# A mixture-of-experts stage that writes its result by slots

## The chip, the cores and the metric

The kernel runs on one core of a Trainium2 chip. Its time is the device time of one launch in microseconds; three launches of the kernel before gave a median of 1982.43 us (1979.96 to 1985.38). The core has five engines with queues of their own: TensorE (PE), VectorE (DVE), ScalarE (ACT), GpSimd (POOL) and SyncE (SP), which here only issues DMAs. Engines wait for each other and for DMAs on semaphores.

## The reference

Two transformer layers over x (2 sequences of 1024 tokens, 256 wide): self-attention, attention to a context of 77 rows, and experts, each added to x. The change is in the last step, the experts of layer 1: every token goes to the one of 8 experts that its router likes best, and the expert's output is scaled by the router's probability (the gate).

```python
def _L1_ffn_ref(x, Wr, br, W1, b1, W2, b2):
    xt = x.reshape(-1, Hd)
    probs = jax.nn.softmax(xt @ Wr + br, axis=-1)
    gate = jnp.max(probs, axis=-1)
    idx = jnp.argmax(probs, axis=-1)
    h1 = jnp.maximum(jnp.einsum('th,ehf->etf', xt, W1) + b1[:, None, :], 0.0)
    ye = jnp.einsum('etf,efh->eth', h1, W2) + b2[:, None, :]
    ...
    y = jnp.einsum('te,eth->th', onehot, ye) * gate[:, None]
...
x = x + _L1_ffn_ref(_layernorm(x, axis=-1), L1_ffn_Wr, ...)
```

## The kernel before

Everything on chip lies in one SBUF tensor, `arena`, and one PSUM tensor of eight banks, `banks`; the profile's rows name only these. Tokens are held as T = 16 tiles of 128 rows: `x` is the running sum (the residual), `h` its normalized rows, `hT` those turned over. The work is written out by hand, engine by engine, in program order; each dependence is a semaphore.

`moe(block, 1, ...)` (from L2066) does the last step. **Routing**: VectorE works out for each token its slot, that is, its place in an order sorted by expert in which each expert begins on a tile of its own; NS = 23 tiles of 128 slots hold any split of 2048 tokens over 8 experts. The chain ends with `posi` (L2244, the slot of each token, as integers) and `eid` (L2251, the expert of each tile). `gate` (L2209) is the gate per token. **Sorting**: POOL sends the 16 tiles of `h` to the scratch tensor `sorted` (`xs_dram`) by 16 indirect DMAs, each row to its slot (L2259). Slots that no token has keep the zeros that `prepare` wrote there at the start (L218). **Expert loop**: SP loads sorted tiles into four buffers `xs` (L2311). For tile t TensorE turns it (`turn`, L2349), multiplies it by W1 of its expert (`hidden`, L2360, with the bias in L2363), turns the result (`turn_hidden`, L2372) and multiplies by W2 (`output`, L2387, bias L2388). ScalarE copies the turned tile (L2409), applies relu (L2414, `h1`) and copies the output to `yb` (L2419); VectorE copies the turned hidden rows (L2433, `h1T`). One step of TensorE's program is turn_hidden(t), turn(t+2), hidden(t+1), output(t). TensorE, ScalarE, VectorE and SP go through the 23 tiles with a loop of four tiles a pass and written-out steps around it. The weights of experts 0 to 4 are loaded while the routing runs, those of 5 to 7 between the tile loads (`load_expert`, 2 MB an expert); POOL waits for each expert's two loads and then counts up `_experts`, on which `hidden` waits. **Back to tokens**: SP stores each `yb` to the scratch tensor `expert_out` (`ys_dram`, L2316). POOL waits for all 23 stores and then gathers the rows of each token tile by `posi` (L2272, 16 indirect DMAs, four buffers `yg`); VectorE computes x + gate * y for each (L2442) and SP stores the tile to the result, `decoded` (L2480).

SP's queue is served in order: a DMA that waits for a semaphore holds back all that stand behind it. The same is true of POOL's.

Of the kernel before, what the change touches and what calls it, by code (L numbers as in the profile page):

```python
# [21 lines left out]
P = 128  # L22
# [70 lines left out]
def build(nc, a, out):  # L93
    ctx = ExitStack()
    with ctx:
        sems = {}
        KEPT = ("const", "w_in", "w1_in", "xw_in", "kblk", "xv", "wr", "xs_clear", "x_in", "out", "e0_x", "ln3_st")
# [18 lines left out]
        ys_dram = scratch("expert_out", [NS * P, D])  # L116
# [62 lines left out]
        def prepare(block):  # L179

            R.at = SIZE - ZW - P
# [4 lines left out]
            def _(sp):  # L186
# [29 lines left out]
                for n0 in range(0, NS * D, ZW):  # L216
                    w = min(ZW, NS * D - n0)
                    sp.dma_start(rows[:, n0:n0 + w], zero_tile[:, 0:w]).then_inc(sem("xs_clear"), 16)  # L218


            @block.gpsimd
            def _(pool):
                pool.memset(zero_tile, 0.0).then_inc(sem("zeroed"), 1)
# [579 lines left out]
        def attention(block, l, causal):  # L803
# [64 lines left out]
            def _(sp):  # L868
# [12 lines left out]
                if l == 0:  # L881

                    sp.wait_ge(sem("xv"), 2 * B)
                    sp.dma_start(w_qkv[1][:, 0:KD, :], a["L1_attn_qkv_w"].rearrange("(k p) n -> p k n", p=P)).then_inc(sem("w1_in"), 16)
                    sp.dma_start(w_qkv[1][:, 2, :], a["L1_attn_qkv_b"].partition_broadcast(P)).then_inc(sem("w1_in"), 16)

# [1179 lines left out]
        def moe(block, l, free_sem, free_val):  # L2066
# [12 lines left out]
            m1, gate, posf = R.f32(T), R.f32(T), R.f32(T)  # L2079
# [12 lines left out]
            yb = [R.f32(D) for _ in range(NTB)]  # L2092
            NY = 4
            yg = [R.f32(D) for _ in range(NY)]
# [79 lines left out]
            def _(dve):  # L2174
# [34 lines left out]
                link(dve.reciprocal(gate, m1))  # L2209
# [44 lines left out]
            def _(pool):  # L2254
# [7 lines left out]
                if big:  # L2262
                    for e in range(E):

                        pool.wait_ge(sem(f"{s}_w{e}"), 2 * 16)
                        pool.nop().then_inc(sem(s + "_experts"), 1)
                for r in range(NTB):
                    pool.wait_ge(sem(f"{s}_yst{r}"), 16 * len(range(r, NS, NTB)))
                for t in range(T):
                    if t >= NY:  # L2270
                        pool.wait_ge(sem(s + "_x"), t - NY + 1)
                    pool.indirect_dma_start(  # L2272
                        out=yg[t % NY], out_offset=None, in_=ys_dram,
                        in_offset=bass.IndirectOffsetOnAxis(ap=posi[:, t:t + 1], axis=0)).then_inc(sem(f"{s}_yg{t % NY}"), 16)

# [29 lines left out]
            def _(sp):  # L2305
# [7 lines left out]
                def store(t, r):  # L2313
                    if big:
                        sp.wait_ge(sem(s + "_yb"), t + 1)
                        sp.dma_start(tile_rows(ys_dram, t), yb[r]).then_inc(sem(f"{s}_yst{r}"), 16)  # L2316


                AHEAD = NTB + 1
                for t in range(AHEAD):  # L2320
                    load(t, t % NTB)
                    if big and t == NTB - 1:
                        for e in range(EARLY, E):
                            load_expert(sp, e)
                for t in range(NTB):
                    load(t + AHEAD, (t + AHEAD) % NTB)
                    store(t, t)
                with sp.Fori(1, (NS - AHEAD) // NTB) as i:
                    for r in range(NTB):
                        load(i * NTB + r + AHEAD, (r + AHEAD) % NTB)  # L2330
                        store(i * NTB + r, r)
                for t in range((NS - AHEAD) // NTB * NTB, NS):
                    if t + AHEAD < NS:
                        load(t + AHEAD, (t + AHEAD) % NTB)
                    store(t, t % NTB)
# [66 lines left out]
            def _(act):  # L2402
                def step(t, r):
                    if inside(t + 2):
                        o = (r + 2) % NTB
                        act.wait_ge(sem(s + "_tp"), t + 3)
                        if late(t + 3 - NTB):
                            act.wait_ge(sem(s + ("_h1p" if big else "_y")), t + 3 - NTB)
                        act.copy(xsT[o], PS[:, TBANK[o], 0:KD * P].rearrange("p (k n) -> p k n", k=KD)).then_inc(sem(s + "_xT"), 1)  # L2409
                    if big and inside(t + 1):  # L2410
# [4 lines left out]
                    if big and inside(t):  # L2415
                        act.wait_ge(sem(s + "_y"), t + 1)
                        if late(t - NTB + 1):
                            act.wait_ge(sem(f"{s}_yst{r}"), (t - r) * (16 // NTB))
                        act.copy(yb[r], PS[:, YBANK[r], 0:D]).then_inc(sem(s + "_yb"), 1)  # L2419
                    if not big and inside(t):  # L2420

                        act.wait_ge(sem(s + "_yb"), t + 1)
                        act.dma_start(tile_rows(ys_dram, t), yb[r]).then_inc(sem(f"{s}_yst{r}"), 16)
                each(act, step)

            @block.vector
            def _(dve):
                def step(t, r):
                    if big and inside(t):
                        dve.wait_ge(sem(s + "_h1tp"), t + 1)  # L2430
                        if late(t):
                            dve.wait_ge(sem(s + "_y"), t)
                        dve.tensor_copy(h1T.rearrange("p (a k) n -> p a (k n)", a=2), PS[:, 4:6, :]).then_inc(sem(s + "_h1T"), 1)  # L2433
                    if not big and inside(t):
                        dve.wait_ge(sem(s + "_y"), t + 1)
# [64 lines left out]
```

## Time and profile before

| | us |
|---|---|
| median of three runs | 1982.43 (1979.96 to 1985.38) |
| the profiled execution | 1987.05 |
| its span, first to last instruction | 1985.3 |
| TensorE busy in the span | 1579.4 (80%) |
| VectorE, ScalarE, POOL busy | 1255.1, 934.1, 482.1 |
| mean granted clock of TensorE | 0.878 |

Busy time is an average over stages with different limits, so what matters is which engine has no gaps in the stage in question. In the profile's rows PE is the matmuls, PEld the weight loads beside them, SPq and POOLq the DMA queues of SP and POOL, and "idle before <-" names what ended an engine's wait. The granted clock is 1.00 at 2.4 GHz and 0.50 at 1.2 GHz.

### The profile page before, as it was taken

How to read it: one execution, taken by the hardware profiler on the slowest of the kernel's cores; microseconds unless marked ns; L12 is line 12 of the kernel's file. 1: busy time of each engine (PE TensorE's matmuls, PEld its weight loads, DVE VectorE, ACT ScalarE, POOL GpSimd, SP SyncE). 2: the span in 40 equal slices, each digit the busy share in tenths (PEclk: the TensorE clock that was granted, in tenths of full speed). 3: DMA queues.
4: the chain of work that ended last, by engine and by line, in shares of the span. 5: the costliest groups of instructions: out<-in, count | busy, mean ns of one | idle time of the engine just before them, and what ended most of it. 6: DMA issues, size and time to landing. Idle time of an engine off the chain costs nothing. (4 is left out here: it accounts for less than half of the span.)

```text
span 1985.3 us, 27618 instructions
## 1 busy us (share of the span) xinstructions
PE 1579.4 (80%) x8891; PEld 871.2 (44%) x8892; DVE 1255.1 (63%) x4695; ACT 934.1 (47%) x1831; POOL 482.1 (24%) x386
## 2 busy tenths in 40 slices
PE   4758999999976488889867676999987882389993
PEld 2431222222224366767656432333326761156662
DVE  6988888887407999999980356777735558401112
ACT  2731777777655445555543340666673651111110
POOL 3760000000003354455542151111111342300003
PEclk9965999999897778888878785999998995689997
DMA  6175133331010000000000059336300121741003
GB/s 196 59 203 79 21 45 44 44 45 20 25 43 1 1 1 2 1 1 1 1 1 1 6 163 170 43 44 86 44 1 1 15 41 32 254 162 33 26 24 93
DMA packets 113013, 102.91 MB, mean 52 GB/s; under 512 B 45095, under 2 KB 88171, under 8 KB 112878
## 3 DMA queue, kind: packets, MB, share of 16 engines
q1 hardware_dynamic: 111345, 97.06, 22.6%
q0 software_dynamic: 1536, 4.20, 0.7%
q8 instruction: 69, 1.13, 0.2%
q14 instruction: 63, 0.52, 0.1%
HBM read 67.61 MB, written 33.35 MB: 51 GB/s over the span
## 5 line engine op out<-in xcount | busy, mean ns | idle before, releaser
L1052 DVE TENSOR_REDUCE arena<-banks 128x2 f32<-128x1024 f32 (+1 forms) x448 | 481.2, 1108 | 149.7 <-PE banks L899 94.3
L988 ACT ACTIVATE arena<-banks 128x512 f32<-128x512 f32 (+3 forms) x896 | 439.9, 557 | 187.3 <-PE banks L938 180.6
L899 PE MATMUL banks<-arena 96*128 96x512 bf16 (+3 forms) x896 | 285.9, 396 | 50.1 <-DVE arena L1052 21.2
L938 PE MATMUL banks<-arena 98*128 98x512 bf16 (+3 forms) x896 | 272.0, 364 | 9.0 <-ACT arena L988 6.8
L950 PE MATMUL banks<-arena 128*32 128x512 f32 (+3 forms) x1792 | 220.8, 565 | 12.6 <-ACT arena L988 6.5
L1654 DVE MATCH_REPLACE8 arena<-arena 128x77 f32<-128x77 f32 x1024 | 213.9, 226 | 0.0
L899 PEld LDWEIGHTS banks<-arena 96*128 96x128 bf16 x896 | 80.6, 102 | 233.7 <-DVE arena L1052 136.9
L938 PEld LDWEIGHTS banks<-arena 98*128 98x128 bf16 x896 | 82.4, 98 | 188.0 <-ACT arena L988 124.1
L2433 DVE COPY arena<-banks 128x1024 f32<-128x1024 f32 x23 | 28.2, 1225 | 206.9 <-PE banks L2372 206.9
L1549 POOL TENSOR_SCALAR arena<-arena 128x256 f32<-128x256 f32 x32 | 39.1, 1223 | 476.2 <-DVE arena L1635 476.1
L1650 DVE MAX8 arena<-arena 128x8 f32<-128x77 f32 x1024 | 149.5, 225 | 1.4
L1343 PE MATMUL banks<-arena 128*128 128x256 f32 x512 | 121.0, 392 | 0.0
L1343 PEld LDWEIGHTS banks<-arena 128*128 128x128 f32 x512 | 97.9, 196 | 18.8 <-issue 4.6
L1016 POOL TENSOR_SCALAR_AFFINE_SELECT arena<-arena 128x512 f32<-128x512 f32 x64 | 40.7, 636 | 249.5 <-ACT arena L988 249.5
L1546 POOL TENSOR_TENSOR arena<-arena 128x1232 f32<-128x1232 f32 x32 | 72.4, 2264 | 105.2 <-DVE arena L1654 105.2
L2387 PE MATMUL banks<-arena 128*128 x368 | 85.8, 385 | 1.4 <-DVE arena L2433 1.4
L1654 DVE MATCH_VALUE_LOAD arena<-arena 128x8 f32 x1024 | 85.1, 83 | 2.7
L2360 PE MATMUL banks<-arena 128*128 x184 | 85.9, 609 | 0.5 <-ACT arena L2409 0.5
L471 PE MATMUL banks<-arena 128*128 128x128 f32 x128 | 26.4, 370 | 66.9 <-DVE arena L426 66.0
L2387 PEld LDWEIGHTS banks<-arena 128*128 128x128 f32 x368 | 67.7, 189 | 19.9 <-issue 11.0
L950 PEld LDWEIGHTS banks<-arena 128*32 128x32 f32 x1792 | 35.4, 108 | 85.0 <-ACT arena L988 60.6
L2272 POOL DMA_INDIRECT arena<-expert_out,arena x16 | 16.0, 1001 | 227.3 <-DMA expert_out<-arena 222.8
(276 smaller groups left out, 2535.2 us busy)
## 6 DMA issues: line engine op xcount, KB each, us to landing
arena<-parts SPq DMA_DIRECT2D x192, 128.0 KB, 7.3
arena<-in_L_ffn_W SPq DMA_DIRECT2D x16, 1024.0 KB, 12.2
parts<-arena SPq DMA_DIRECT2D x24, 512.0 KB, 9.1
v<-arena SPq DMA_DIRECT2D x32, 256.0 KB, 2.3
arena<-v SPq DMA_DIRECT2D x16, 512.0 KB, 11.1
arena<-sorted SPq DMA_DIRECT2D x23, 128.0 KB, 2.1
expert_out<-arena SPq DMA_DIRECT2D x23, 128.0 KB, 1.7
sorted<-arena SPq DMA_DIRECT2D x5, 512.0 KB, 7.4
```

The costliest lines, as they stand in the source:

```text
L899: mm = pe.matmul(bank[:, 0:w], qst[r][0:KS, j, i * P:(i + 1) * P], kst[r][0:KS, j, kb * BANK:kb * BANK + w], start=True, stop=not diag)
L938: pe.matmul(bank, kst[r][0:KM, j, kt * P:(kt + 1) * P], qst[r][0:KM, j, half * BANK + lo:(half + 1) * BANK], start=True, stop=True).then_i ...
L950: mm = pe.matmul(PS[SLOT * j:SLOT * (j + 1), 7, lo:BANK], vst[u % NST][:, kt, j, :], prob[:, gi % 2 * G + j, lo:BANK], start=(kt == 0), st ...
L988: act.activation(prob[:, gi % 2 * G + j, lo:BANK], PS[:, 4 + n % 3, 0:BANK - lo], ACT.Exp, scale=SCALE).then_inc(sem(s + "_exp"), 1)
L1016: pool.affine_select(out=block_, in_=block_, compare_op=ALU.is_ge, fill=0.0, base=0, pattern=[[0, G], [1, P]], channel_multiplier=-1).then ...
L1052: dve.tensor_reduce(m2[u % 2][:, 2 * pair:2 * pair + 2, i, kb], PS[:, 2 * (n % 2):2 * (n % 2) + 2, 0:w], AX.X, ALU.max).then_inc(sem(s + " ...
L1343: mm = pe.matmul(PS[:, OB, 0:D], hmT[:, n, :], WeT[:, n // KD, n % KD, :], start=False, stop=(n == 2 * E - 1))
L1546: return pool.tensor_tensor(dst, src, m8[t % 2][:, 0, :, 0:1].to_broadcast([P, NH, C]), ALU.subtract)
L1650: dve.max(m8[r][:, k, hd, :], src[:, hd, :]).then_inc(sem(s + "_m" if k == 0 else f"{s}_m{k}"), 1)
L1654: dve.match_replace(out=left[r][:, hd, :], in_to_replace=m8[r][:, k, hd, :], in_values=src[:, hd, :], imm_value=LOWEST).then_inc(sem(f"{s} ...
L2360: pe.matmul(PS[:, 2 + half, :], xsT[r][:, k, :], W1[:, bass.ds(e * (KD * F) + k * F + half * BANK, BANK)], start=(k == 0), stop=False)
L2387: pe.matmul(ps, lhs[:, k, :], W[:, bass.ds(e * (nk * D) + k * D, D)], start=(k == 0), stop=False)
```

## The change

Two more things are sorted beside the rows of `h`. A scratch tensor `sorted_rows` takes the rows of `x`, and a scratch tensor `slots` takes two 4-byte values per slot, the gate and the token's number (`kept`/`token`: gate and number side by side). Both are prepared early: `slots` is filled with the number 2048, which is no token, at the start, and `sorted_rows` gets its zeros by a copy of the still empty `sorted` at the end of layer 0's attention. POOL issues 32 more indirect DMAs behind the 16 of `h`, two per token tile. SP waits for them at one place of its queue and then loads all slots at once (`weight` and `target` are two views of them) and the first four tiles of `sorted_rows` (`xr`, four buffers). In the loop VectorE computes for each finished tile yb = weight * yb + xr, by slots (`finish`), and POOL scatters yb's rows to the result by `target`; a number over 2047 is left out by the bound. The stores to `expert_out`, the gathers by token, the multiply-adds behind them and the stores of the result are gone. `yb` has six buffers instead of four. SP, ScalarE and VectorE have their loops written out; TensorE's program is the same.

```diff
-    ys_dram = scratch("expert_out", [NS * P, D])
+    slots_dram = scratch("slots", [NS * P, 2], I32)
+    rows_dram = scratch("sorted_rows", [NS * P, D])
...
+            sp.wait_ge(sem("unused"), 1)
+            sp.dma_start(slots_dram.rearrange("(p s) a -> p (s a)", p=P), unused).then_inc(sem("slots_clear"), 16)
+            pool.iota(unused, pattern=[[0, 2 * NS]], base=B * S, channel_multiplier=0).then_inc(sem("unused"), 1)
...
+                sp.wait_ge(sem("xs_clear"), XS_CLEAR)
+                sp.dma_start(rows_dram, xs_dram).then_inc(sem("rows_clear"), 16)
...
-        m1, gate, posf = R.f32(T), R.f32(T), R.f32(T)
+        m1, posf = R.f32(T), R.f32(T)
+        kept = R.f32(2 * T)
+        gate = kept.rearrange("p (t a) -> p t a", a=2)[:, :, 0]
+        token = kept.bitcast(I32).rearrange("p (t a) -> p t a", a=2)
+        slots = R.f32(2 * NS)
+        weight = slots.rearrange("p (s a) -> p s a", a=2)
+        target = slots.bitcast(I32).rearrange("p (s a) -> p s a", a=2)
...
-        yb = [R.f32(D) for _ in range(NTB)]
-        NY = 4
-        yg = [R.f32(D) for _ in range(NY)]
+        NY, NX = 6, 4
+        yb = [R.f32(D) for _ in range(NY)]
+        xr = [R.f32(D) for _ in range(NX)]
...
-            link(dve.reciprocal(gate, m1))
+            dve.reciprocal(gate, m1).then_inc(sem(s + "_gate"), 1)
...
                 pool.indirect_dma_start(
                     out=xs_dram, out_offset=bass.IndirectOffsetOnAxis(ap=posi[:, t:t + 1], axis=0),
                     in_=h[:, t, :], in_offset=None).then_inc(sem(s + "_sc"), 16)
-            if big:
-                for e in range(E):
-                    pool.wait_ge(sem(f"{s}_w{e}"), 2 * 16)
-                    pool.nop().then_inc(sem(s + "_experts"), 1)
-            for r in range(NTB):
-                pool.wait_ge(sem(f"{s}_yst{r}"), 16 * len(range(r, NS, NTB)))
+            pool.iota(token[:, :, 1], pattern=[[P, T]], base=0, channel_multiplier=1).then_inc(sem(s + "_token"), 1)
+            pool.wait_ge(sem(s + "_token"), 1)
+            pool.wait_ge(sem(s + "_gate"), 1)
+            pool.wait_ge(sem("slots_clear"), 16)
+            pool.wait_ge(sem("rows_clear"), 16)
+            for e in range(EARLY):
+                pool.wait_ge(sem(f"{s}_w{e}"), 2 * 16)
+                pool.nop().then_inc(sem(s + "_experts"), 1)
             for t in range(T):
-                if t >= NY:
-                    pool.wait_ge(sem(s + "_x"), t - NY + 1)
                 pool.indirect_dma_start(
-                    out=yg[t % NY], out_offset=None, in_=ys_dram,
-                    in_offset=bass.IndirectOffsetOnAxis(ap=posi[:, t:t + 1], axis=0)).then_inc(sem(f"{s}_yg{t % NY}"), 16)
+                    out=rows_dram, out_offset=bass.IndirectOffsetOnAxis(ap=posi[:, t:t + 1], axis=0),
+                    in_=x[:, t, :], in_offset=None).then_inc(sem(s + "_kept"), 16)
+                pool.indirect_dma_start(
+                    out=slots_dram, out_offset=bass.IndirectOffsetOnAxis(ap=posi[:, t:t + 1], axis=0),
+                    in_=token[:, t, :], in_offset=None).then_inc(sem(s + "_kept"), 16)
+            for e in range(EARLY, E):
+                pool.wait_ge(sem(f"{s}_w{e}"), 2 * 16)
+                pool.nop().then_inc(sem(s + "_experts"), 1)
+            for t in range(NS):
+                pool.wait_ge(sem(s + "_fin"), t + 1)
+                pool.indirect_dma_start(
+                    out=out.rearrange("b n d -> (b n) d"),
+                    out_offset=bass.IndirectOffsetOnAxis(ap=target[:, t, 1:2], axis=0),
+                    in_=yb[t % NY], in_offset=None, bounds_check=B * S - 1, oob_is_err=False
+                    ).then_inc(sem(f"{s}_out{t % NY}"), 16)
+            for r in range(NY):
+                pool.wait_ge(sem(f"{s}_out{r}"), 16 * len(range(r, NS, NY)))
...
-            def store(t, r):
-                if big:
-                    sp.wait_ge(sem(s + "_yb"), t + 1)
-                    sp.dma_start(tile_rows(ys_dram, t), yb[r]).then_inc(sem(f"{s}_yst{r}"), 16)
+            def load_rows(t):
+                if t >= NX:
+                    sp.wait_ge(sem(s + "_fin"), t - NX + 1)
+                sp.dma_start(xr[t % NX], tile_rows(rows_dram, t)).then_inc(sem(f"{s}_xr{t % NX}"), 16)
-                if big and t == NTB - 1:
+                if t == NTB - 1:
-            for t in range(NTB):
-                load(t + AHEAD, (t + AHEAD) % NTB)
-                store(t, t)
-            with sp.Fori(1, (NS - AHEAD) // NTB) as i:
-                for r in range(NTB):
-                    load(i * NTB + r + AHEAD, (r + AHEAD) % NTB)
-                    store(i * NTB + r, r)
-            for t in range((NS - AHEAD) // NTB * NTB, NS):
-                if t + AHEAD < NS:
-                    load(t + AHEAD, (t + AHEAD) % NTB)
-                store(t, t % NTB)
+            for t in range(AHEAD, NS + NTB + 2):
+                if t < NS:
+                    load(t, t % NTB)
+                if t == NTB + 3:
+                    sp.wait_ge(sem(s + "_kept"), 2 * 16 * T)
+                    sp.dma_start(weight.bitcast(I32), slots_dram.rearrange("(s p) a -> p s a", p=P)).then_inc(sem(s + "_slots"), 16)
+                    for n in range(NX):
+                        load_rows(n)
+                if t >= NTB + 6:
+                    load_rows(t - NTB - 2)
...
-            def step(t, r):
+            for t in range(-2, NS):
-                    o = (r + 2) % NTB
-                    act.wait_ge(sem(s + "_tp"), t + 3)
-                    if late(t + 3 - NTB):
-                        act.wait_ge(sem(s + ("_h1p" if big else "_y")), t + 3 - NTB)
-                    act.copy(xsT[o], PS[:, TBANK[o], 0:KD * P].rearrange("p (k n) -> p k n", k=KD)).then_inc(sem(s + "_xT"), 1)
-                if big and inside(t + 1):
+                    n = t + 2
+                    act.wait_ge(sem(s + "_tp"), n + 1)
+                    if n >= NTB:
+                        act.wait_ge(sem(s + "_h1p"), n + 1 - NTB)
+                    act.copy(xsT[n % NTB], PS[:, TBANK[n % NTB], 0:KD * P].rearrange("p (k n) -> p k n", k=KD)
+                             ).then_inc(sem(s + "_xT"), 1)
+                if inside(t + 1):
-                if big and inside(t):
+                if inside(t):
-                    if late(t - NTB + 1):
-                        act.wait_ge(sem(f"{s}_yst{r}"), (t - r) * (16 // NTB))
-                    act.copy(yb[r], PS[:, YBANK[r], 0:D]).then_inc(sem(s + "_yb"), 1)
-            each(act, step)
+                    if t >= NY:
+                        act.wait_ge(sem(f"{s}_out{t % NY}"), 16 * (t // NY))
+                    act.copy(yb[t % NY], PS[:, YBANK[t % NTB], 0:D]).then_inc(sem(s + "_yb"), 1)
-            def step(t, r):
-                if big and inside(t):
-                    dve.wait_ge(sem(s + "_h1tp"), t + 1)
-                    if late(t):
-                        dve.wait_ge(sem(s + "_y"), t)
-                    dve.tensor_copy(h1T.rearrange("p (a k) n -> p a (k n)", a=2), PS[:, 4:6, :]).then_inc(sem(s + "_h1T"), 1)
-            each(dve, step)
-            for t in range(T):
-                dve.wait_ge(sem(f"{s}_yg{t % NY}"), 16 * (t // NY + 1))
-                dve.scalar_tensor_tensor(out=x[:, t, :], in0=yg[t % NY], scalar=gate[:, t:t + 1], in1=x[:, t, :],
-                                         op0=ALU.mult, op1=ALU.add).then_inc(sem(s + "_x"), 1)
-                if l == 0 and t:
-                    row_stats(dve, "ln3", t - 1, s + "_x")
-            if l == 0:
-                row_stats(dve, "ln3", T - 1, s + "_x")
+            def finish(t):
+                if t == 0:
+                    dve.wait_ge(sem(s + "_slots"), 16)
+                dve.wait_ge(sem(s + "_yb"), t + 1)
+                dve.wait_ge(sem(f"{s}_xr{t % NX}"), 16 * (t // NX + 1))
+                dve.scalar_tensor_tensor(out=yb[t % NY], in0=yb[t % NY], scalar=weight[:, t, 0:1], in1=xr[t % NX],
+                                         op0=ALU.mult, op1=ALU.add).then_inc(sem(s + "_fin"), 1)
+            done = 0
+            for t in range(NS):
+                dve.wait_ge(sem(s + "_h1tp"), t + 1)
+                if t:
+                    dve.wait_ge(sem(s + "_y"), t)
+                dve.tensor_copy(h1T.rearrange("p (a k) n -> p a (k n)", a=2), PS[:, 4:6, :]).then_inc(sem(s + "_h1T"), 1)
+                while done < min(t, 2 * (t - 5)):
+                    finish(done)
+                    done += 1
+            for t in range(done, NS):
+                finish(t)
...
-        @block.sync
-        def _(sp):
-            for t in range(T):
-                sp.wait_ge(sem("e1_x"), t + 1)
-                sp.dma_start(out[t // TB, (t % TB) * P:(t % TB + 1) * P, :], x[:, t, :]).then_inc(sem("out"), 16)
-            sp.wait_ge(sem("out"), 16 * T)
```

Three places, on the engines that wait or are waited for there. On **POOL**, from the last step of the layer-norm ahead of the routing to the end; `sorted` is the scratch tensor of h's rows, `expert_out` that of the experts' rows, `decoded` the result. Before:

```order
L2063 TENSOR_TENSOR arena<-arena 128x256 x16
L2253 UNCONDITIONAL_BRANCH
L2259 DMA sorted<-arena 2944x256 x16
L2272 DMA arena<-expert_out,arena 128x256 x16
L2465 UNCONDITIONAL_BRANCH
```

After:

```order
L2070 TENSOR_TENSOR arena<-arena 128x256 x16
L2266 UNCONDITIONAL_BRANCH
L2272 DMA sorted<-arena 2944x256 x16
L2275 IOTA arena 128x16
L2284 DMA sorted_rows<-arena 2944x256
L2287 DMA slots<-arena 2944x2
...
L2295 DMA decoded<-arena 2048x256 x23
L2484 UNCONDITIONAL_BRANCH
```

The pair of L2284 and L2287 comes 16 times; the 16 gathers have become 23 scatters, each of which waits for its own tile.

On **VectorE**, the end of the expert loop; the 128x1024 copies are h1T, the SCALAR_TENSOR_TENSOR rows the multiply-adds. Before:

```order
L2430 REGISTER_ALU
L2433 COPY arena<-banks 128x1024
L2292 REGISTER_ALU
L2292 COMPARE_AND_BRANCH
L2433 COPY arena<-banks 128x1024 x3
L2442 SCALAR_TENSOR_TENSOR arena<-arena 128x256 x16
L2465 UNCONDITIONAL_BRANCH
```

After, the first multiply-adds and the last ones:

```order
L2446 UNCONDITIONAL_BRANCH
L2461 COPY arena<-banks 128x1024 x7
L2453 SCALAR_TENSOR_TENSOR arena<-arena 128x256 x2
L2461 COPY arena<-banks 128x1024
...
L2453 SCALAR_TENSOR_TENSOR arena<-arena 128x256
L2461 COPY arena<-banks 128x1024
L2453 SCALAR_TENSOR_TENSOR arena<-arena 128x256 x2
L2484 UNCONDITIONAL_BRANCH
```

Two multiply-adds stand behind each of the copies of tiles 6 to 10, one behind each later copy, and two behind the last.

On **SP**, the start of the expert loop; `arena<-sorted` are the tile loads. Before:

```order
L2115 DMA arena<-in_L_ffn_W 128x8x256
L2311 DMA arena<-sorted 128x256 x2
L2316 DMA expert_out<-arena 128x256
L2311 DMA arena<-sorted 128x256
L2316 DMA expert_out<-arena 128x256
```

After:

```order
L2128 DMA arena<-in_L_ffn_W 128x8x256
L2337 DMA arena<-sorted 128x256 x4
L2355 DMA arena<-slots 128x23x2
L2342 DMA arena<-sorted_rows 128x256 x4
L2337 DMA arena<-sorted 128x256 x3
L2342 DMA arena<-sorted_rows 128x256
L2337 DMA arena<-sorted 128x256
```

The load of the slots, which waits for all 32 new scatters, stands between the loads of tiles 7 and 8.

## Rows read from the trace of the kernel before

**Rows 1.** Windows: us, busy us of each engine (instructions), granted clock, DMA share, GB/s.
```profile
core 0: us, PE busy (x) PEld busy (x) DVE busy (x) ACT busy (x) POOL busy (x), PEclk, DMA share, GB/s
...
1757.00:1957.00 200.00, 198.53 (x814) 123.90 (x812) 26.94 (x22) 37.24 (x65) 0.00 (x0) 1.00 0.10 31
1957.00:1985.30 28.30, 0.00 (x0) 0.00 (x0) 7.75 (x16) 0.36 (x1) 16.02 (x16) 0.55 0.52 153
```

**Rows 2.** Chain of waits, the tail: start us, us, what.
```profile
1956.74 0.23 PE banks L2388
1956.99 0.38 ACT arena L2419
1957.39 1.71 DMA expert_out<-arena
...
1959.22 0.80 issue
1960.02 0.99 POOL arena L2272
...
1979.59 3.08 DMA arena<-expert_out,arena
...
1982.70 0.48 DVE arena L2442
```

**Rows 3.** Groups by line, 1757 us to the end: busy us, mean ns, idle before.
```profile
L2433 DVE COPY arena<-banks 128x1024 f32<-128x1024 f32 x22 | 26.9, 1225 | 173.0 <-PE banks L2372 173.0
...
L2442 DVE SCALAR_TENSOR_TENSOR arena<-arena 128x256 f32<-128x256 f32 x16 | 7.8, 485 | 22.6 <-DMA arena<-expert_out,arena 22.4
```

**Rows 4.** Timeline, routing to the first experts: start us, us, what [idle before].
```profile
1716.55 0.18 DVE L2244 CAST arena<-arena 128x16 int32<-128x16 f32 x1
...
1717.03 1.23 POOL L2259 DMA_INDIRECT sorted<-arena  x1 [33.88 <-DVE arena L2244]
...
1736.28 0.96 POOL L2259 DMA_INDIRECT sorted<-arena  x1 [0.30 <-issue]
1738.71 1.78 SPq L2311 DMA_DIRECT2D arena<-sorted  x4
...
1742.45 6.48 PE L2360 MATMUL banks<-arena 128*128 x8 [0.49 <-ACT arena L2409]
...
1750.31 5.07 SPq L2311 DMA_DIRECT2D arena<-sorted  x2
```

**Rows 5.** DMA issues of the tile loads (ns) and landings, min/median/max; z stores last.
```profile
L2311 SPq DMA_DIRECT2D arena<-sorted x23: 337/352/4027, 1738.7 to 1906.2; - x23
...
DMA to landing us min/median/max: 2.0/2.1/11.7
...
DMA to landing us min/median/max: 3.0/3.0/4.1
```

**Rows 6.** Timeline of one step of the expert loop, tile 6.
```profile
1806.21 0.38 PE L2349 MATMUL banks<-arena 128*128 128x128 f32 x2
1806.41 1.23 DVE L2433 COPY arena<-banks 128x1024 f32<-128x1024 f32 x1 [7.87 <-PE banks L2372]
...
1814.48 0.37 ACT L2419 COPY arena<-banks 128x256 f32<-128x256 f32 x1 [2.85 <-PE banks L2388]
...
1815.50 1.23 DVE L2433 COPY arena<-banks 128x1024 f32<-128x1024 f32 x1 [7.87 <-PE banks L2372]
```

**Rows 7.** Windows of the scatters, and of the loads of experts 5 to 7.
```profile
1732.00:1738.00 6.00, 0.00 (x0) 0.00 (x0) 0.00 (x0) 0.00 (x0) 4.02 (x5) 0.50 0.28 100
...
1746.00:1750.00 4.00, 3.46 (x7) 1.12 (x5) 0.00 (x0) 0.50 (x1) 0.00 (x0) 0.74 1.08 380
```

**Rows 8.** Timeline: TensorE's first work, and SP in layer 0.
```profile
17.10 9.58 PE L471 MATMUL banks<-arena 128*128 128x128 f32 x32 [17.10 <-DVE arena L426]
...
26.71 0.39 SPq L284 DMA_DIRECT2D arena<-in_L_xattn_Wk  x1
...
532.41 0.46 SPq L885 DMA_DIRECT2D arena<-in_L_attn_qkv_b  x1
583.47 3.96 SPq L1182 DMA_DIRECT2D arena<-in_L_ffn_expert_w  x8
```

**Rows 9.** Timeline of POOL in the tail.
```profile
1971.49 1.13 POOL L2272 DMA_INDIRECT arena<-expert_out,arena  x1 [0.30 <-issue]
```

More of the change, by code:

```diff
@@ L96, in build @@
         sems = {}
-        KEPT = ("const", "w_in", "w1_in", "xw_in", "kblk", "xv", "wr", "xs_clear", "x_in", "out", "e0_x", "ln3_st")
+        KEPT = ("const", "w_in", "w1_in", "xw_in", "kblk", "xv", "wr", "xs_clear", "x_in", "e0_x", "ln3_st", "slots_clear", "rows_clear")
         def sem(name):
@@ L179, in prepare @@
         def prepare(block):
-            R.at = SIZE - ZW - P
+            R.at = SIZE - ZW - P - 2 * NS
+            unused = R.f32(2 * NS).bitcast(I32)
             zero_tile = R.f32(ZW)
@@ L2414, in step @@
                         act.activation(h1.rearrange("p (a n) -> p a n", a=2), PS[:, 2:4, :], ACT.Relu).then_inc(sem(s + "_h1"), 1)
-                    if big and inside(t):
+                    if inside(t):
                         act.wait_ge(sem(s + "_y"), t + 1)
-                        if late(t - NTB + 1):
-                            act.wait_ge(sem(f"{s}_yst{r}"), (t - r) * (16 // NTB))
-                        act.copy(yb[r], PS[:, YBANK[r], 0:D]).then_inc(sem(s + "_yb"), 1)
-                    if not big and inside(t):
-                        act.wait_ge(sem(s + "_yb"), t + 1)
-                        act.dma_start(tile_rows(ys_dram, t), yb[r]).then_inc(sem(f"{s}_yst{r}"), 16)
@@ L2424, in _ @@
-                each(act, step)
+                        if t >= NY:
+                            act.wait_ge(sem(f"{s}_out{t % NY}"), 16 * (t // NY))
+                        act.copy(yb[t % NY], PS[:, YBANK[t % NTB], 0:D]).then_inc(sem(s + "_yb"), 1)
             @block.vector
             def _(dve):
-                def step(t, r):
-                    if big and inside(t):
-                        dve.wait_ge(sem(s + "_h1tp"), t + 1)
-                        if late(t):
-                            dve.wait_ge(sem(s + "_y"), t)
-                        dve.tensor_copy(h1T.rearrange("p (a k) n -> p a (k n)", a=2), PS[:, 4:6, :]).then_inc(sem(s + "_h1T"), 1)
-                    if not big and inside(t):
-                        dve.wait_ge(sem(s + "_y"), t + 1)
-                        if late(t - NTB + 1):
-                            dve.wait_ge(sem(f"{s}_yst{r}"), (t - r) * (16 // NTB))
-                        dve.tensor_copy(yb[r], PS[:, YBANK[r], 0:D]).then_inc(sem(s + "_yb"), 1)
```

## The prediction

> **What bounds the kernel now.** I read the windows first, to find the stage that the change is in. From 1757 to 1957 us TensorE is busy 198.53 of 200.00 us, at a granted clock of 1.00 (the upper level, 2.4 GHz), while VectorE works 26.94, ScalarE 37.24 and POOL nothing; from 1957 to the end TensorE does nothing at all and POOL is busy for 16.02 of 28.30 us [rows 1]. So the layer-1 experts are bound by TensorE, one tile every 200/22 = 9.09 us (VectorE makes 22 copies in the 200 us), and behind them stands a tail in which only data moves. The chain of waits tells what the tail is made of [rows 2]: the last matmuls end at 1956.74 + 0.23 = 1956.97; a copy (0.38); the store of that tile to the scratch tensor (1.71); POOL's start (0.80 of issue); 16 gathers, one after another; a landing of 3.08; a multiply-add of 0.48; the last store of the result. The span ends at 1985.3, so 28.3 us lie behind the last matmul. No other stage is touched in what its engines compute.
>
> **Part by part: the tail.** The store, the 16 gathers, their multiply-adds and the 16 result stores go. What is left behind the last matmul is one tile's way out. (1) ScalarE's copy, 0.38, ends at 1957.37 [rows 2]. (2) One multiply-add of 128x256 in the same form as before, 485 ns [rows 3], with 0.05 to start: 1957.9. (3) POOL reacts to it: after VectorE's cast of the positions (1716.55 + 0.18) POOL began at 1717.03, 0.30 later [rows 4]; after the DMA wait of the tail it took 0.80 to 0.93 [rows 2]. I take 0.30, the nearer kind of releaser: 1958.2. (4) The scatter: from the start of the last scatter, 1736.28, to the load that waits for all of them, 1738.71, are 2.43 us [rows 4]; a gather took 3.08 from start to landing [rows 2]. The end comes out between 1958.2 + 2.43 = 1960.6 and 1958.8 + 3.1 = 1961.9; I take 1961.0, near the scatter's row, as it is the same direction. **Gain: 1985.3 - 1961.0 = 24.3 us.** The scatter of tile 21 is out by then: its multiply-add stands directly behind the last h1T copy, 3 us earlier. The reference's own router sends 374, 85, 137, 684, 297, 58, 52 and 361 tokens to the eight experts of these inputs, which fill 20 of the 23 tiles, so the last three scatters write no row; I take nothing for that.
>
> **The new steps beside the matmuls.** Each is weighed against the moment at which TensorE would feel it.
> - *Sorting rows and slots.* POOL issues 32 more scatters right behind the 16. At 0.96 + 0.30 = 1.26 to 1.27 a piece [rows 4] they take 32 x 1.27 = 40.6 us, from about 1738 to 1778.6; with a landing of 2.4, 1781. The new wait for that stands on SP's queue; behind it are the slot load, four row loads and the tile loads from tile 8 on. Tile 8 is turned at 1806.21 [rows 6]. A tile load lands in 2.1, and six issues at 0.35 to 0.4 take up to 2.4 [rows 5], so the wait may end as late as 1801. Slack 20 us.
> - *The slot load* reads 2944 pieces of 8 bytes. No row shows it; the nearest is the z store, 2048 pieces of 64 bytes, 3.0 to 4.1 us [rows 5]. By pieces that is 4.3, up to 5.9 if all 4.1 us were per piece; none is free. VectorE wants it at its first multiply-add, behind the h1T copy at 1806.41, and is late for TensorE only at the next copy, 1815.50 [rows 6]. Hidden.
> - *Multiply-adds.* VectorE does one per tile, two in five of the tiles: 0.97 in a period of 9.09 in which it does a copy of 1.23 [rows 3]. Hidden. ScalarE's output copy gains a wait on the scatter six tiles back; the tightest is tile 6: its copy stands at 1814.48 [rows 6], tile 0's scatter lands at 1808.1 + 0.3 + 3.1 = 1811.5. Slack 3 us, and what is queued behind it on ScalarE (the next h1) isn't due for another 5.
> - *POOL's order.* Experts 5 to 7 are now announced only behind the 32 scatters, 1779; expert 5 first comes at tile 15, some 100 us later. Experts 0 to 4 are announced before them, one iota and five short waits after 1737.3, and the first hidden matmul came at 1742.45 [rows 4]. Hidden.
> - *Contention.* A row scatter costs 0.28 of 1.27 us [rows 7] = 0.36 us of all DMA engines; a slot scatter between 0 and the same. From 1742 to 1761 the engines are full (share 1.08) with experts 5 to 7, and tile 4's load, queued behind them, landed at 1750.31 + 11.7 = 1762.0 [rows 4, 5]. Some 16 scatters in that time push it back by 8 x 0.36 to 16 x 0.36, 2.9 to 5.8 us, to at most 1767.8; tile 4 is turned at 1806.21 - 4 x 9.09 = 1769.8. Hidden by 2 us at worst. The first tile load, on the chain at 1738.71, meets one row scatter: 0 to 0.36 us, **I take 0.2**. From the other side: if POOL's queue got nothing until 1762, the wait would end at 1762 + 40.6 + 2.4 = 1805, 4 us past 1801. Bounds 0 to 4 us for TensorE; I take 0, since with shared engines the scatters go on.
> - *Layer 0 and the start.* The iota is ahead of POOL's constants, 128x46, and TensorE first runs at 17.10 [rows 8]; the slot clearing is SP's next issue behind its zero stores, and SP's next due load is at 26.71. The copy of 3 MB from scratch to scratch goes out at about 533 and SP's next load at 583.47 [rows 8]; at the 380 GB/s that the expert loads got [rows 7], 3 MB take 8 us, and 16 if reading and writing add. All hidden by 50 us; without that cover the copy would cost up to 16.
> - Loops written out on SP, ScalarE and VectorE: TensorE, whose loop is unchanged, bounds the stage. Nothing.
>
> **A rule against it.** Beside VectorE's multiply-adds POOL's gathers took up to 1.13 instead of 0.96 [rows 4, 9]: small. The Trainium skill, SBUF — State Buffer, section "Who interferes with whom", says that VectorE in a 2-port mode locks POOL out for a whole instruction, and its section "A bandwidth-pool intuition that's wrong (but worth ruling out)" that a POOL-issued DMA of 0.62 us takes about 3.1 next to a VectorE copy. By that, as an estimate, 32 x 3.4 = 109 us, the wait would end 48 us past 1801 and the time be 2006 instead of 1958. The h1T copy, though, reads PSUM and is there for 1.23 of 9.09 us, so I give this little weight.
>
> **Rivals.** (A) Contention is dearer than the engines' shares tell, and TensorE waits once for tile 4 or tile 8: 2 to 8 us of the gain gone, 1960 to 1966 on the median's scale. For it: the share of 1.08. Against: the slacks of 2 and 20 us. (B) **Slower**: scatters beside the running stage go out at a far longer pitch, because POOL is held while VectorE copies. Place: the 32 scatters of rows and slots. The wait on SP stalls TensorE from a pitch of (1801 - 2.4 - 1738)/32 = 1.9 us; the gain of 24 is used up at 2.65 and the kernel is slower by 0.3% at 2.85. At 3.0 it stalls 35 us: 1958 + 35 = 1993. Against: one copy per 9.09 us can hold about one scatter in seven, 1.23/7 = 0.18 each, pitch 1.45. (C) A scatter with a bound check, which no row shows, takes d instead of 0.96. It adds d - 1 in the tail: at 5 us 1962. Only above 9.09 does POOL bound the stage. Lower bound: the row's 0.94. (D) The gain isn't there since the last scatter waits in a backlog of POOL. Two multiply-adds a tile bring 2.5 us of POOL work per 9.09, so the backlog is gone by tile 10; a backlog of six tiles would give back 6 x 1.27 = 8: 1966.
>
> **How the numbers follow.** The profiled execution took 1987.05 (span 1985.3 and 1.75 around it); minus 24.3 plus 0.2 gives 1962.95. The median of the three runs shown is 1982.43, 4.6 below; the same difference there gives 1982.43 - 24.1 = 1958.3. Forecast 0.78; A 0.09; B 0.05; C 0.04; D 0.04. Range: 23.4 to 24.7 from the tail and the spread of the three runs (1979.96 to 1985.38, 2.7 either way) give about 1955; A's and D's upper ends and the bound of 4 us reach to 1966. I take 1954 to 1967. About 0.3%, 6 us, is what a measurement of this kernel tells from no change. Faster by more: forecast, A, C and D less 0.02 for a stall that eats the gain, 0.93; within: 0.02; slower: 0.05.
>
> **What would show it.** Right: the span ends about 4 us after the last matmul, with 23 scatters to the result; TensorE's period stays 9.09 with no wait between tiles 4 and 9; the slot load issues near 1781. Wrong: a TensorE wait on a tile load or on the h1T copy around tiles 4 to 9 (A, B), a slot load after 1801 (B), scatters to the result of several us (C), or more than one of them behind the last matmul (D).

## The result and the profile after

| us | before | after |
|---|---|---|
| median | 1985.38 | 1978.82 |
| runs, lowest to highest | 13 runs, 1979.96 to 1989.72 | 13 runs, 1973.95 to 1985.99 |
| the profiled execution, its span | 1987.05, 1985.3 | 1982.30, 1980.6 |
| last matmul's end | 1956.97 | 1970.32 |
| from there to the end of the span | 28.3 | 10.3 |

The ratio is 0.9969, 95% interval 0.9955 to 0.9982: faster by 0.3%, 6.6 us, where 24.1 were forecast, and outside the range. The profiled spans say where the rest went: the tail became shorter by 18.0 us instead of 24.3, and TensorE ended 13.35 us later. These are two separate losses.

**First loss: TensorE waits for tile 4.** The chain of waits of the kernel after, where the experts begin (start us, us, what):

```profile
1738.79 2.77 DMA arena<-sorted
...
1742.79 6.26 PE banks L2384 x8
...
1757.34 22.57 DMA arena<-sorted
...
1779.96 0.69 PE banks L2373 x2
...
1780.94 5.95 PE banks L2384 x8
...
1792.55 3.44 PE banks L2384 x8
```

No DMA stood in the chain here before, apart from the first load. The tile load that SP issued at 1757.34 landed 22.57 us later. The timeline of TensorE and of SP's queue, same stretch:

```profile
1759.98 1.09 PE L2396 MATMUL banks<-arena 128*128 128x128 f32 x8
...
1769.08 1.09 PE L2396 MATMUL banks<-arena 128*128 128x128 f32 x8
1779.96 0.69 PE L2373 MATMUL banks<-arena 128*128 128x128 f32 x2 [9.79 <-DMA arena<-sorted]
...
1791.24 1.09 PE L2396 MATMUL banks<-arena 128*128 128x128 f32 x8
```

```profile
1742.28 5.43 SPq L2128 DMA_DIRECT2D arena<-in_L_ffn_W  x1
1747.76 8.15 SPq L2126 DMA_DIRECT2D arena<-in_L_ffn_W  x1
1755.95 1.34 SPq L2128 DMA_DIRECT2D arena<-in_L_ffn_W  x1
1757.34 14.71 SPq L2337 DMA_DIRECT2D arena<-sorted  x4
1782.40 0.37 SPq L2355 DMA_DIRECT2D arena<-slots  x1
```

TensorE stood for 9.79 us. It also paid for the pause: the eight hidden matmuls behind it took 5.95 us instead of 3.44, and the windows below show why, a granted clock of 0.59 in the wait and 0.62 behind it, where 0.50 is 1.2 GHz and 1.00 is 2.4. From one tile's turning of the hidden rows (L2396) at 1769.08 to the next tile's at 1791.24 are 22.16 us instead of 9.10: the stall cost 13.06.

```profile
1770.20:1779.90 9.70, 0.00 (x0) 0.00 (x0) 1.22 (x1) 0.00 (x0) 6.41 (x7) 0.59 0.74 208
1780.90:1786.90 6.00, 5.96 (x9) 2.39 (x10) 0.00 (x0) 0.16 (x1) 0.00 (x0) 0.62 0.44 52
```

(Windows of after; columns as in [rows 1].) Tile 4's load was late for two reasons in a row: SP issued it 7.0 us later than before (1750.31 in [rows 4]), since the expert loads ahead of it took longer to issue (one of them 8.15 us, the longest before 5.97), and it then landed in 22.6 us instead of 11.7. Both say that the DMA engines moved less. The same 20 us of the expert loads, before and after, windows first:

```profile
1742.70:1762.70 20.00, 18.89 (x61) 9.94 (x62) 2.45 (x2) 3.17 (x5) 0.00 (x0) 0.87 0.96 338
1742.70:1758.70 16.00, 14.88 (x43) 7.41 (x44) 1.22 (x1) 2.42 (x3) 0.00 (x0) 0.83 1.05 377
1758.70:1762.70 4.00, 4.00 (x20) 2.54 (x19) 1.23 (x1) 0.75 (x2) 0.00 (x0) 1.00 0.59 185
```

```profile
1742.40:1762.40 20.00, 18.49 (x60) 9.87 (x61) 2.45 (x2) 3.47 (x6) 15.12 (x17) 0.86 1.04 237
```

and the DMA view of the two stretches of 20 us, queue, packets, MB and share of 16 engines (q1 carries SP's transfers, q0 POOL's):

```profile
q1 hardware_dynamic: 4478, 6.75, 95.4%
```

```profile
q1 hardware_dynamic: 2344, 3.93, 87.5%
q0 software_dynamic: 485, 0.80, 16.5%
```

Before, the loads all but ran out in the last 4 us, so 377 and not 338 GB/s is what they get on full engines; after, the engines are full over the whole stretch (share 1.04). A megabyte of SP's loads took 0.954 x 20/6.75 = 2.83 us of all engines before, but 0.875 x 20/3.93 = 4.45 after. POOL's scatters themselves are only 16.5% of the time; what they cost stands in the duration of the *other* packets.

**Second loss: POOL's closing drain.** The chain of waits of after, at its end, and POOL's last instruction there (L2484, the block of layer 1; min/median/max in ns, first and last start in us), then the same instruction in the kernel before (L2465):

```profile
1970.09 0.23 PE banks L2412
...
1970.34 0.38 ACT arena L2444
...
1970.75 0.50 DVE arena L2453
...
1971.30 0.52 issue
...
1972.03 0.98 POOL decoded L2295
```

```profile
L2484 POOLq COMPARE_BRANCH  x1: 38/38/38, 1974.3 to 1974.3; - x1
L2484 POOLq DRAIN  x1: 5860/5860/5860, 1974.5 to 1974.5; - x1
```

```profile
L2465 POOLq DRAIN  x1: 5614/5614/5614, 1978.4 to 1978.4; - x1
L2465 SPq COMPARE_BRANCH  x1: 38/38/38, 1984.9 to 1984.9; - x1
```

Everything has landed by 1974.3, 4.0 us behind the last matmul, as the tail was reckoned. Then POOL drains for 5.86 us, and only then does the program end. Before, a drain of 5.61 lay from 1978.4 to 1984.0 beside the last gathers, multiply-adds and stores; SP, which waited for the result's stores, went on at 1984.9.

The other new steps are small. Groups of after, with min/median/max:

```profile
L2287 POOL DMA_INDIRECT slots<-arena x16: 954/958/961, 1739.6 to 1777.5; - x16
```

```profile
L2295 POOL DMA_INDIRECT decoded<-arena x23: 982/983/1002, 1822.1 to 1972.0; - x23
...
DMA to landing us min/median/max: 2.1/2.4/3.4
```

### The profile page after: what moved, and what is told of

Read it like the earlier page. It is cut to its first block and busy times, and to the rows that moved or that the text cites. A ratio compares the mean times of both kernels' runs of the same rounds, so it can differ in the third digit from the quotient of the medians.

```text
span 1980.6 us, 27578 instructions
## 1 busy us (share of the span) xinstructions
PE 1582.6 (80%) x8891; PEld 871.7 (44%) x8892; DVE 1256.1 (63%) x4702; ACT 933.9 (47%) x1831; POOL 518.8 (26%) x427
## 3 DMA queue, kind: packets, MB, share of 16 engines
q1 hardware_dynamic: 112225, 98.03, 23.5%
## 5 line engine op out<-in xcount | busy, mean ns | idle before, releaser
L2295 POOL DMA_INDIRECT decoded<-arena x23 | 22.6, 984 | 171.9 <-DVE arena L2453 170.4
## 6 DMA issues: line engine op xcount, KB each, us to landing
sorted_rows<-sorted SPq DMA_DIRECT2D x1, 2944.0 KB, 14.2
```

## The experiments

The start of the experts moves by some us from run to run (first tile load issued at 1732.8 to 1740.2 in these profiles). So each profile is read from there: the stretch from the first tile load's issue to the last matmul's end (218.3 before, 231.9 after), and the tail from that to the span's end (28.3 and 10.3). The windows of the loads are 20 us long and begin 4 us behind that issue. All edits are to the kernel after, except where said; a time without a ratio is that of one run.

**Which scatter?** Slots late:

```diff
 for t in range(T):
     pool.indirect_dma_start(out=rows_dram, ...)
-    pool.indirect_dma_start(out=slots_dram, ...)
 for e in range(EARLY, E):
     pool.wait_ge(sem(f"{s}_w{e}"), 2 * 16)
     pool.nop().then_inc(sem(s + "_experts"), 1)
+for t in range(T):
+    pool.indirect_dma_start(out=slots_dram, ...)
```

> Edit to the changed kernel: the 16 row scatters go out first, then the announcements of experts 5 to 7, and only behind them the 16 slot scatters, so none of these goes out beside the expert loads. In the changed kernel TensorE waited 9.79 us for tile 4's load, which landed 22.6 us after its issue at 1757.34. Theory S (8-byte pieces: a slot scatter holds up the DMA engines far beyond its bytes, some 0.75 us of all engines each): nearly all of the stall is gone, tile 4 lands within 12 us of its issue, and the last matmul ends 11 to 13 us earlier than at 1970.32. Theory R (any indirect scatter beside the loads, or the rows' bytes): the same 16 row scatters are in the window at twice the density, the stall stays at 5 us or more. Both: the slot load's wait ends near 1790, still ahead of 1801.

```profile
1741.90:1761.90 20.00, 18.62 (x61) 9.96 (x62) 2.45 (x2) 3.17 (x5) 12.27 (x13) 0.86 1.03 378
1774.00:1782.00 8.00, 8.00 (x35) 5.20 (x33) 1.23 (x1) 1.53 (x3) 6.17 (x7) 1.00 0.02 1
```

```profile
q1 hardware_dynamic: 3375, 5.69, 78.9%
```

(The DMA view of the first of these windows.)

Measured: 1968.6 us beside 1983.0 for the kernel before; no wait for tile 4, 218.7 us to the last matmul, slot load at 1790.27. Theory S holds. With the row scatters alone the engines moved 378 GB/s, as before while its loads lasted (377), and a megabyte of SP's loads took 0.789 x 20/5.69 = 2.77 us of them (2.83 before). And the slot scatters by themselves, in the second row, take a share of 0.02 and land in 4.1 us (median): they cost next to nothing where nobody else needs the engines.

The mirror, rows late:

```diff
 for t in range(T):
-    pool.indirect_dma_start(out=rows_dram, ...)
     pool.indirect_dma_start(out=slots_dram, ...)
 for e in range(EARLY, E):
     pool.wait_ge(sem(f"{s}_w{e}"), 2 * 16)
     pool.nop().then_inc(sem(s + "_experts"), 1)
+for t in range(T):
+    pool.indirect_dma_start(out=rows_dram, ...)
```

> The mirror of the run before: the 16 slot scatters go out first, beside the expert loads, then the announcements, and the 16 row scatters only behind them. Theory S: the stall for tile 4 stays at 5 to 10 us, since all 16 slot scatters are in the window. Theory R: it shrinks below 3 us, since the slots carry 16 KB in all and the rows are what moves. If both this run and the one before have a stall, the number of scatters counts, not their kind.

```profile
1742.30:1762.30 20.00, 18.88 (x61) 10.04 (x62) 2.45 (x2) 3.16 (x5) 12.18 (x13) 0.86 1.00 179
```

```profile
q1 hardware_dynamic: 1997, 3.55, 96.3%
```

Measured (the second row is the DMA view of the window): 1979.42; TensorE waited 7.84 us for tile 4, 229.1 to the last matmul. 13 slot scatters, 1 KB each, left the engines 179 GB/s where 13 row scatters left them 378; the rows had no part in this stall.

**What of the slots is dear?** Entries of 512 bytes (the padding is written too; the edits that fill and load the slots in the new layout are left out here and below):

```diff
-slots_dram = scratch("slots", [NS * P, 2], I32)
+slots_dram = scratch("slots", [NS * P, 128], I32)
...
-kept = R.f32(2 * T)
+kept = R.f32(128 * T)
...
+pool.iota(token[:, :, 2:], pattern=[[0, T], [0, 126]], base=0, channel_multiplier=0)
```

> Edit to the changed kernel: a slot's entry is 512 bytes long instead of 8 (gate, token number and padding), so the slot scatters write 64 times the bytes with as many pieces, at the same places of the program; one more POOL instruction fills the padding ahead of the 16 first scatters' successors. Theory S (short pieces): the engines' throughput between 1742 and 1770 rises from 239 GB/s back towards the 360 to 380 of the kernel before, and the wait for tile 4 falls from 9.79 us to under 3. Theory R, or the number of scatters: the wait stays at 7 us or more.

```profile
1742.30:1762.30 20.00, 18.89 (x61) 10.09 (x62) 2.45 (x2) 3.16 (x5) 15.12 (x17) 0.86 1.03 381
```

Measured: 1969.02, no wait, 218.7. 64 times the bytes by as many pieces cost less. So neither bytes nor the number of scatters or pieces is the cause; but this run changes two things, the length of a piece and the distance of neighbours. Three runs take them apart: 8-byte pieces at a pitch of 512 bytes, 64-byte entries (the edit above with 16 for 128), and 8-byte pieces at a pitch of 32 (the edit below with 4 for 64).

```diff
-slots_dram = scratch("slots", [NS * P, 2], I32)
+slots_dram = scratch("slots", [NS * P * 64, 2], I32)
...
+dve.tensor_scalar(posw, posf, 64.0, None, ALU.mult)
...
-out=slots_dram, out_offset=bass.IndirectOffsetOnAxis(ap=posi[:, t:t + 1], axis=0),
+out=slots_dram, out_offset=bass.IndirectOffsetOnAxis(ap=posw[:, t:t + 1], axis=0),
```

> What of the 8-byte pieces is dear: their length, or that neighbours share a line of memory? Each slot's 8 bytes are written alone at a pitch of 512 bytes (the scatter's positions are 64 times as large, one more small VectorE instruction); place and number of the scatters as in the changed kernel. Theory length: the throughput beside the scatters stays near 240 GB/s and the wait for tile 4 at 7 us or more. Theory neighbours: it rises to 350 or more, and the wait goes, as with the 512-byte entries.

```profile
1741.30:1761.30 20.00, 18.74 (x60) 9.88 (x61) 2.45 (x2) 3.16 (x5) 15.12 (x17) 0.86 1.05 374
```

> A slot's entry is 64 bytes long, between the 8 bytes of the changed kernel and the 512 of the wide run, everything else as in the wide run. If any piece under 512 bytes is dear: throughput near 240 GB/s and a wait for tile 4 of 7 us or more. [...]

```profile
1739.20:1759.20 20.00, 18.89 (x61) 9.93 (x62) 2.45 (x2) 3.17 (x5) 15.24 (x16) 0.86 1.04 373
```

> The 8-byte pieces at a pitch of 32 bytes instead of 512 (where they cost nothing) or 8 (the changed kernel). If neighbours are dear because they share 64 bytes of memory: part of the loss is back, throughput from 1742 to 1762 between 238 and 377 GB/s, and tile 4's load lands 15 us or more after its issue. If they must share 32 bytes or less: 370 GB/s or more and no wait, as at 512.

```profile
1743.40:1763.40 20.00, 18.84 (x61) 10.04 (x62) 2.45 (x2) 3.16 (x5) 15.13 (x17) 0.85 1.04 366
```

Measured: 1968.09, 1965.84 and 1970.14; no wait in any, 218.8, 218.6 and 218.7 to the last matmul (the differences in time are those of the start). My first reading, that short pieces are dear, falls: 8-byte pieces cost nothing at a pitch of 32 bytes or more. What is dear are 8-byte entries that lie 8 bytes apart, as those of the change do. Where between 8 and 32 the limit lies, and which part of the memory's path pays, no run tells. Nor do the runs tell the distance of neighbours from the size of the region: all slots fill 23.5 KB at a pitch of 8 and 94 KB at a pitch of 32.

**Is it only the order of SP's queue?** Expert loads spread out:

```diff
 for t in range(AHEAD):
     load(t, t % NTB)
-    if t == NTB - 1:
-        for e in range(EARLY, E):
-            load_expert(sp, e)
 for t in range(AHEAD, NS + NTB + 2):
     if t < NS:
         load(t, t % NTB)
+    if NTB + 1 <= t < NTB + 1 + E - EARLY:
+        load_expert(sp, EARLY + t - NTB - 1)
```

> Edit to the changed kernel: SyncE issues the loads of experts 5, 6 and 7 one behind each of the loads of tiles 5, 6 and 7, instead of all three ahead of tile 4's load. The scatters stay as they are. Any theory of contention on the DMA engines: tile 4 no longer has three experts (6 loads) ahead of it and lands in time, the 9.79 us and the 2.5 us of matmuls at the lower clock behind it go, and the last matmul ends near 1958, 12 us earlier. If instead TensorE is held by something other than what is queued ahead of tile 4 (the tile's store, a semaphore of POOL), the stall stays at its 9.79 us.

```profile
1742.10:1762.10 20.00, 18.56 (x60) 9.85 (x61) 2.45 (x2) 3.37 (x6) 15.13 (x17) 0.86 1.01 218
```

Measured: 1969.0, no wait, 218.9. The engines are as slow as in the kernel after (218 GB/s against 237), yet TensorE doesn't feel it, as tile 4 no longer stands behind six megabytes. The loss of throughput is the cause, the order of the queue made it a stall.

**The drain.** First another engine waits, so that POOL's drain can begin sooner:

```diff
 @block.gpsimd
-    for r in range(NY):
-        pool.wait_ge(sem(f"{s}_out{r}"), 16 * len(range(r, NS, NY)))
 @block.sync
+    for r in range(NY):
+        sp.wait_ge(sem(f"{s}_out{r}"), 16 * len(range(r, NS, NY)))
```

> Edit to the changed kernel: SyncE instead of POOL waits for the scatters to the result, so POOL has nothing behind its last scatter and its last instruction of the program, a drain of 5.86 us, can start there instead of at the landing. In the changed kernel the last matmul ended at 1970.32, the last scatter 2.6 us later, the landing came at 1974.5, the drain behind it, and the span ended at 1980.6. Theory D (the drain is a fixed piece of POOL's time, in the open because the wait stands ahead of it): the drain starts some 2.7 us behind the last matmul and the span ends 8 us behind it instead of 10.3, 2 to 3 us saved. Rival: the drain itself waits for the transfers, and then it is 2 us longer and nothing is saved. The stall for tile 4 stays.

```profile
L2484 POOLq DRAIN  x1: 7078/7078/7078, 1971.0 to 1971.0; - x1
L2484 SPq DRAIN  x1: 7/7/7, 1973.7 to 1973.7; - x1
```

Measured: tail 8.8 instead of 10.3; ratio to before 0.9968 (0.9953 to 0.9982), which 1.5 us can't move. The drain began with POOL's last scatter and ended at 1978.1, 5.84 behind the scatter's own end (1971.26 + 0.98 = 1972.24). Had it waited for the transfers, which SP saw done by 1973.7, and then taken its 5.86, it would have ended at 1979.5 or later, so it does not wait for them. It took 1.2 us longer than 5.86, and only 1.5 us were saved where I had expected 2 to 3. Whether it waits for the scatter instruction isn't shown: in the kernel before it ended at 1984.0, only 3.4 us behind the end of the last gather (1979.59 + 1.01). Together with late slots:

> Slots behind the announcements (as in the run with late slot scatters, 1968.6) and SyncE waiting for the result. Theories S and D together: last matmul near 1956.5, the span's end 8 us behind it, near 1964.5, and a time of 1966 where the kernel before takes 1983. If the drain waits for the transfers itself: 1968.5 as without the second edit.

Measured: ratio 0.9920 (0.9907 to 0.9934), 1966.99 beside 1983.07; 218.7 and a tail of 8.8. Then the drain taken out of the last block:

```diff
-with nc.Block() as block:
+with nc.Block(no_gpsimd_drain=True) as block:
```

> The changed kernel with one edit: its last block ends without POOL's drain (all engines still meet, and POOL still waits for every scatter to the result). Theory D: the 5.86 us go, the span ends 4.3 to 4.5 us behind the last matmul as the prediction's tail had it, and the time falls by 5.9 us. Rival: a closing piece of the program that no row shows takes the drain's place, and the time stays though the span shrinks. The stall for tile 4 stays, near 10 us.

```profile
1958.60:1963.00 4.40, 0.00 (x0) 0.00 (x0) 0.49 (x1) 0.37 (x1) 0.98 (x1) 0.81 0.01 0
```

Measured: tail 4.4; ratio 0.9925 (0.9908 to 0.9942), 1967.62 beside 1983.43. From 0.9969 that is 8.7 us, more than the drain. The profiled run had a shorter stall too, 3.66 us of waiting and 225.5 to the last matmul; the four profiles with a stall have 3.66, 7.71, 7.84 and 9.79 us, and why it is short here isn't shown (245 GB/s in the window, against 237). Of the gain the drain's part is what the tail lost, 5.9. The same edit to the kernel before:

> The kernel before, its last block without POOL's drain. Theory D: the drain of 5.61 us lay beside the last gathers, multiply-adds and stores and ended 0.9 us ahead of the last of them, so its removal is worth nothing: 28 us behind the last matmul as before (less 1 at most). Rival: the drain costs its whole length in any kernel, and the tail falls to 23.

```profile
1956.16 0.22 PE banks L2388
...
1982.54 0.48 DVE arena L2442
```

(Chain of waits.) Measured: 1987.03 (one run, beside 1983.43), a tail of 28.8 instead of 28.3: worth nothing there, as the drain lay beside other work.

**Both taken away**, 64-byte entries and no drain:

> 64-byte entries (no stall in that run) and the last block without POOL's drain: both causes taken away. If these two are the whole of what the prediction missed, the span is 1985.3 - 24.1 = 1961 (minus 2 or plus 1 by the start, which moves by some us between runs), first tile load to last matmul 218.6 us as in the kernel before, and the time 0.988 of before, near 1959 to 1961 where before takes 1983. If not, some third loss of more than 2 us shows as a wait of TensorE or behind the last matmul.

```profile
1736.80:1756.80 20.00, 18.87 (x61) 10.15 (x62) 2.45 (x2) 3.17 (x5) 15.20 (x16) 0.86 1.02 368
1951.60:1956.00 4.40, 0.00 (x0) 0.00 (x0) 0.48 (x1) 0.36 (x1) 0.98 (x1) 0.78 0.01 0
```

Measured: 1962.54 beside 1983.43, ratio 0.9889 (0.9873 to 0.9906). First load to the end of the span: 218.8 + 4.4 = 223.2, before 246.6, so 23.4 us less where 24.1 were forecast: no third loss of more than 2 us is left. The span itself, 1956.0, lies below the 1959 to 1962 expected, as the start came 5.9 us earlier than before instead of at most 2; the median lies 1.5 us above the 1959 to 1961. The run with late slots and SyncE waiting has no stall either and a tail of 8.8: from its 0.9920 to 0.9889 are 6 us for a tail 4.4 us shorter, so the drain counts in the time and not only in the span. This version is faster than both kernels.

## Why the prediction was wrong

Right were these: the stage that bounds the kernel; the period of 9.09 us, which stood at 9.10; the landing of the last scatter 4.0 us behind the last matmul, though by luck in part: POOL took 0.78 to react where 0.30 was taken, the scatter, which writes no row here, landed 2.3 us behind its start where 2.8 was taken, and the two cancel; a pitch of 1.26 for all 32 scatters and the wait's end at 1782.4, forecast 1781 (the last scatter landed in 4.9 where 2.4 was taken); the slot load in 4.1, forecast 4.3; the copy of 3 MB in 14.2, inside 8 to 16. Rivals B, C and D fell, at a pitch of 1.26, scatters to the result of 0.98 and one of these behind the last matmul. The Trainium skill, SBUF — State Buffer, section "A bandwidth-pool intuition that's wrong (but worth ruling out)", has a POOL-issued DMA take some 3.1 us beside a VectorE copy; nothing of the kind is in the trace, where the longest slot scatter was 961 ns with an h1T copy every 9 us beside them, but that copy reads PSUM, and no copy within SBUF ran beside the 32 scatters.

Two steps failed.

**"Contention", and with it "Hidden by 2 us at worst".** The price of a slot scatter was bounded "between 0 and the same" as a row scatter, 0.36 us of all engines, from the engines' own busy share. For the row scatters the price held: 0.238 x 20/13 = 0.37 us in the run with rows alone. The profile of before had no scattered 8-byte write, and the share of a row scatter was the wrong kind of bound from above: it prices the time of the scatter's own packets, not what these do to the packets of others. By the DMA views, a megabyte of loads took 4.45 - 2.83 = 1.62 us more of the engines, which is 6.4 us for the 3.93 MB of the stretch; nine slot scatters lie in it, and the row scatters did not slow the loads' packets, so a slot scatter cost about 0.7 us. The run with slots alone gives the same: 0.963 x 20/3.55 = 5.43 us a megabyte, 2.60 more, 9.2 us for 3.55 MB, by 13 slot scatters. The number of scatters was too small as well: 16 were counted ahead of tile 4, but as its load slipped all 32 came in, and as an estimate 16 x 0.36 + 16 x 0.7 = 17 us is nearly the 17.9 by which it landed later than before. (That the engines were full to 1761 was misread: it was to 1758.7. Tile 4's landing at 1762.0, from which the step counted, stands all the same.) Tile 4 was to be in by 1767.8 at worst and came at 1779.9, and the clock's fall behind a wait of 9.8 us, which the step did not reckon with at all, added the rest of 13.06. Rival A had the place and the mechanism, TensorE waiting for tile 4, but its upper end of 8 us hung on the same bound, and its 0.09 was too little for a margin of 2 us under an unknown.

**"The tail"** ended with the landing. A program's end was taken to be its last transfer, and of the drain nothing was said, though before's trace has it, 5.61 us long and ending 0.9 ahead of the end of SP's last wait. The edit took away the 24 us of work that hid it. This is 5.86 of the missing gain.

The sum in profiled spans: -24.3 from the tail as forecast; +13.7 for the stretch to the last matmul (13.06 of stall, and 0.6 for the first loads beside the scatters, where 0.2 was taken; without a stall the runs have 0.3 to 0.7 there, 218.6 to 218.9); +6.3 for the tail (5.86 of drain and 0.4 of closing events); and a start 0.3 earlier. That is -4.6; measured, 1980.6 - 1985.3 = -4.7.

A page that bears on the first step: the Trainium skill, DMA: Bandwidth & Descriptors, section "Specifications", says that transfers under 512 bytes miss line rate, as the engine then reads, modifies and writes back. Read as a price for the loads beside them, it would make the 8-byte pieces at a pitch of 512 as dear as those at 8, and the 64-byte entries dear too. The runs do not bear out this reading, 374 and 373 GB/s beside them against 237: for the loads it is the spacing of the entries that counts here. The scatters' own rate, of which the page speaks, was not measured.

## What to carry to other kernels

Scattered small writes beside bulk loads are priced by the throughput the loads lose, not by the scatters' own share; give each entry 32 bytes or more of its own, or send them when the engines are idle. A load that TensorE needs soon belongs ahead of those it needs late: here six megabytes ahead of tile 4 turned a loss of throughput into a stall of 9.8 us, and the lower clock behind it added 2.5. Before counting a shortened tail as gain, look for what ended just ahead of the old end, the closing instructions of each engine included.

## What the hardware showed that I had not expected

- Scattering 128 entries of 8 bytes at a pitch of 8 bytes cost the loads beside it about 0.7 us of all 16 engines (an estimate from two runs), while such scatters by themselves took a share of 0.02. At a pitch of 32 bytes or more the loss is gone (366 to 381 GB/s in the windows, against 179 to 245).
- POOL's drain at the end of the program took 5.6 to 7.1 us; at the end of the first block, in which POOL issues no DMA, it took 0.75. Where SyncE waited for the result, it ended 4.4 us after the transfers were done. What sets its length isn't shown.
- A pause of TensorE of 9.8 us made the next eight matmuls take 5.95 us instead of 3.44, at a granted clock of 0.62.
